# Which engine makes which features, and when GpSimd starts a group of them

## What was changed

`ON_POOL` is the number of pairs of each group whose feature GpSimd makes (2), `ON_DVE` that of VectorE (1 or 0). Before, GpSimd had pairs 0 and 1 and VectorE pair 2; now VectorE has pair 0 where it has one, and GpSimd the next two. ScalarE's pairs stay. VectorE makes the feature of a pair right behind the reduction of the same number c in the next group. GpSimd now waits for the reductions of the whole group where it waited for that of each pair. `place(m)` comes ahead of the features of the last group instead of behind them, and the waits on `placed` and `pool_feat` are set to that.

```diff
--- before.py
+++ after.py
@@ -1032,7 +1032,7 @@
             def _(dve):
                 def feature(m, j, gg, c, ahead=False):
 
-                    if ahead or ON_POOL[gg] <= c < ON_POOL[gg] + ON_DVE[gg]:
+                    if ahead or c < ON_DVE[gg]:
                         b, pair0 = slot_parts(m)
                         dve.tensor_scalar(feat[:, j, QUADS * gg + c, :], kT[:, bass.ds(b * N, N)],
                                           q2[:, bass.ds(pair0 + GROUPS * c + gg, 1)], 0.0,
@@ -1274,7 +1274,7 @@
                         if m or h:
                             pool.wait_ge(placed, 2 * m + h)
                         pool.wait_ge(lifted, (m + 1) * GT)
-                        made = min(m + 1, MB - 2) * sum(ON_POOL)
+                        made = min(m * sum(ON_POOL) + sum(ON_POOL[:-1]), (MB - 2) * sum(ON_POOL))
                         pool.wait_ge(pool_feat, made)
                         pool.tensor_copy(v[h * A:(h + 1) * A, :, :, h], sums[h * A:(h + 1) * A, j]).then_inc(placed, 1)
 
@@ -1290,17 +1290,17 @@
 
                     b, j = m // BB, m % 2
                     before = (m - 2) * sum(ON_POOL) + sum(ON_POOL[:gg])
-                    mine = range(ON_POOL[gg])
-                    if gg == 0 and m > 2:
-                        pool.wait_ge(placed, 2 * (m - 2))
+                    mine = range(ON_DVE[gg], ON_DVE[gg] + ON_POOL[gg])
                     if before == 0 or (m % BB == 0 and gg == 0):
                         if b > 1:
                             pool.wait_ge(pool_cut, before - BB * sum(ON_POOL))
                         pool.tensor_scalar(negq[:, b % 2, :], q2[:, b * N // 2:(b + 1) * N // 2], -1.0, None,
                                            ALU.mult).then_inc(negq_ready, 1)
                         pool.wait_ge(negq_ready, b + 1)
+                    if gg == GROUPS - 1:
+                        pool.wait_ge(placed, 2 * (m - 1))
+                    pool.wait_ge(reduced, (m - 2) * PAIRS + QUADS * (gg + 1))
                     for c in mine:
-                        pool.wait_ge(reduced, (m - 2) * PAIRS + QUADS * gg + c + 1)
                         at = m * PAIRS + GROUPS * c + gg
                         pool.tensor_scalar(feat[:, j, QUADS * gg + c, :], kT[:, b * N:(b + 1) * N], HUGE, negq[:, b % 2, at - b * N // 2:at - b * N // 2 + 1],
                                            ALU.min, ALU.max).then_inc(pool_cut, 1)
@@ -1314,9 +1314,12 @@
                     for gg in range(GROUPS):
                         if gg == LIFT_AT:
                             lift(m)
+                        if gg == GROUPS - 1 and m + 2 < MB:
+                            place(m)
                         if m + 2 < MB:
                             features(m + 2, gg)
-                    place(m)
+                    if m + 2 >= MB:
+                        place(m)
 
             @block.tensor
             def _(pe):
```

## The program it belongs to

```python
q = jnp.einsum('bnc,ac->bna', X, Wq)
k = jnp.einsum('bnc,ac->bna', X, Wk)
e = jax.nn.relu(_rho_signed_sqrt(q[:, :, None, :] + k[:, None, :, :]))   # sqrt(relu(q+k)+eps), nearly
scores = jnp.einsum('bija,a->bij', e, Wphi)
ex = jnp.exp(scores - max)
denom = jnp.sum(ex, axis=-1)
part1 = jnp.einsum('bij,bjc->bic', ex, Vy)
Ew = jnp.einsum('bij,bija->bia', ex, e)
part2 = jnp.einsum('bia,ca->bic', Ew, We_w) + We_b * denom[..., None]
return (part1 + part2) / (denom[..., None] + EPS_DEN)
```

## Baseline

| | before |
|---|---|
| time, median of 3 (lowest to highest) | 1449.18 us (1443.72 to 1449.21) |
| the profiled execution: time, span | 1449.18 us, 1447.5 us |
| mean granted TensorE clock | 0.966 |
| busy: PE, DVE, ACT, POOL | 1227.6, 1211.2, 1135.4, 888.7 us |
| chain that ended last | PE 30%, DVE 27%, issue 10% |

### One profiled run, no edit

How to read it: one execution, slowest core, us unless ns; L and a number is a source line. 1 busy time by engine, 2 the same in 40 slices (tenths; PEclk the granted TensorE clock), 3 DMA queues, 4 the chain that set the end, 5 groups by cost and what they waited for, 6 DMA issues and landing times.

```text
span 1447.5 us, 24958 instructions
## 1 busy us (share of the span) xinstructions
PE 1227.6 (85%) x6185; PEld 588.1 (41%) x6185; DVE 1211.2 (84%) x3409; ACT 1135.4 (78%) x1292; POOL 888.7 (61%) x1294
## 2 busy tenths in 40 slices
PE   3799888888864789998899888998889989899887
PEld 2477565665641233333333333333333333333333
DVE  4675777777565898999999999899999999999997
ACT  1665766676524899999999999998999999999950
POOL 1553632222200488888888888888888888888820
PEclk9999999999967899999999999999999999999998
DMA  5001100000000000000000100001000000000001
GB/s 184 9 11 21 24 7 0 0 1 1 1 0 19 15 20 19 19 29 25 18 18 18 29 25 18 18 18 29 25 18 18 19 28 25 18 18 23 29 22 33
DMA packets 38786, 31.66 MB, mean 22 GB/s; under 512 B 6150, under 2 KB 35609, under 8 KB 38738
## 3 DMA queue, kind: packets, MB, share of 16 engines
q1 hardware_dynamic: 37714, 29.76, 7.0%
q0 software_dynamic: 1024, 1.35, 0.6%
HBM read 29.10 MB, written 2.75 MB: 22 GB/s over the span
## 4 chain that ended last, share of the span: by engine, by line
PE 30%; DVE 27%; issue 10%; DVEq 2%; ACT 1%; ACTq 0%
DVE arena L1051 15%; PE ps L1328 9%; PE ps L1341 8%; DVE arena L1037 5%; PE ps L1405 4%; PE ps L1385 4%; DVE s L1083 3%; PE ps L1377 2%; PE ps L1359 2%; DVE x L1094 2%; DVE nmax L1043 1%; DVEq L1094 1%; DVE spread L1103 1%; ACT arena L1188 1%; DVEq L1050 1%
## 5 line engine op out<-in xcount | busy, mean ns | idle before, releaser
L1051 DVE SCALAR_TENSOR_TENSOR arena<-arena,ps 128x512 f32<-128x512 f32 x1024 | 664.9, 678 | 69.5 <-PE ps L1341 69.3
L1188 ACT ACTIVATE arena<-arena,eps 128x4096 f32<-128x4096 f32 x128 | 474.2, 3708 | 5.8 <-ACT arena L1176 5.4
L1305 POOL TENSOR_SCALAR arena<-kT,negq 128x512 f32<-128x512 f32 x480 | 343.9, 722 | 177.2 <-DVE arena L1051 168.0
L1341 PE MATMUL ps<-spread,sel 128*128 128x512 f16 x1024 | 357.4, 386 | 97.3 <-DVE arena L1051 91.1
L1311 POOL TENSOR_SCALAR arena<-arena,q 128x512 f32<-128x512 f32 x480 | 347.9, 735 | 22.4
L1341 PEld LDWEIGHTS ps<-spread,sel 128*128 128x128 f16 x1024 | 93.5, 97 | 488.3 <-DVE arena L1051 422.1
L1328 PE MATMUL ps<-arena,phi_cols 128*32 128x512 f32 x2048 | 273.7, 608 | 20.5 <-ACT arena L1188 20.5
L1176 ACT ACTIVATE arena<-kT,q 128x512 f32 (+1 forms) x330 | 217.0, 712 | 41.9 <-DVE arena L1051 41.9
L462 POOL TENSOR_SCALAR kT<-kT,region 128x512 f32<-128x512 f32 x128 | 88.7, 693 | 211.4 <-DVE region L587 210.8
L512 ACT ACTIVATE kT<-ps,region 128x512 f32<-128x512 f32 x128 | 87.8, 686 | 109.3 <-DVE region L582 107.8
L582 DVE TENSOR_REDUCE region<-ps 128x1 f32<-128x512 f32 x128 | 88.4, 690 | 83.5 <-PE ps L687 82.2
(11 more groups left out here) (196 smaller groups left out, 1743.7 us busy)
## 6 DMA issues: line engine op xcount, KB each, us to landing
wge<-in_e_wg SPq DMA_DIRECT2D x32, 256.0 KB, 2.7
w1e<-in_e_w SPq DMA_DIRECT2D x32, 128.0 KB, 2.1
w2e<-in_e_w SPq DMA_DIRECT2D x32, 128.0 KB, 2.1
w3e<-in_e_w SPq DMA_DIRECT2D x32, 128.0 KB, 2.1
region<-in_w SPq DMA_DIRECT2D x1, 2048.0 KB
out<-x SPq DMA_DIRECT2D x4, 256.0 KB, 2.8
region<-in_wqk SPq DMA_DIRECT2D x1, 512.0 KB, 5.2
region<-in_wv SPq DMA_DIRECT2D x1, 512.0 KB, 5.9
```

The lines of the kernel that those rows point to most:

```text
L1051: dve.scalar_tensor_tensor(feat[:, j, k, :], feat[:, j, k, :], 1.0, psB[:, k % BANKS, :], ALU.mult, ALU.mult, accum_out=sums[:, j, gg, c:c ...
L1188: act.activation(grp, grp, ACT.Sqrt, bias=eps[:]).then_inc(e_ready, 2)
L1305: pool.tensor_scalar(feat[:, j, QUADS * gg + c, :], kT[:, b * N:(b + 1) * N], HUGE, negq[:, b % 2, at - b * N // 2:at - b * N // 2 + 1], A ...
L1341: pe.matmul(psB[:, k % BANKS, :], sel[:, gg, c, :], spread[:, j, :], start=True, stop=True).then_inc(bc_done, 1)
```

## On the chip

The kernel now needs 1.2% more time.

The changed kernel takes 1464.59 us (median of 3, 1461.4 to 1467.53) against 1449.18: ratio 1.0118, interval 1.0069 to 1.0168. It is slower by 1.2%, clear of the noise, where 1445 us was forecast. The profiled execution of the changed kernel is not one of the three; it took 1470.05 us, and that of the kernel before 1449.18.

What follows compares the result with a forecast made beforehand. The prediction took VectorE, in turns with TensorE, to bound the steady part. It summed 30 tiles of 0.15 + 0.2 - 0.5 = -0.15 us to about -4 us, so 1445 us, range 1433 to 1460.

Steps and rivals of the forecast that it cites:

- The feature, made two reductions earlier in group 3, fills a wait for a broadcast: Group 3: VectorE's 0.83 us feature, made earlier, fills its 0.41 us wait for the third broadcast; gain 0.5 us a tile.
- may meet GpSimd less, as others take 0.5 us: Group 3: VectorE's moved feature, 0.83 us before, may collide less with GpSimd, since other features take 0.5 us.
- The lift comes 0 to 0.3 us late: Tile's end: GpSimd lifts the silu's tanh 0 to 0.3 us late for VectorE, counted as 0.15 us lost a tile.
- The feature moved in group 7 delays the start of the next tile by 0.2 us: Group 7: VectorE's feature moved ahead delays the broadcasts of the next tile's start, about 0.2 us lost.
- ScalarE's late root costs nothing: Groups 0 and 1: ScalarE's root starts a microsecond later, in front of ScalarE's idle time; nothing counted.
- The sum, about -4 us: Whole kernel: 30 tiles of 0.15 + 0.2 - 0.5 = -0.15 us, giving 1445 us.
- The other side: Lift 0.3 us late, tile's start costs 0.3, filled wait reappears: +0.3 us a tile net and more, 1459 us; slower 0.28.

## Looking back

### Why the prediction was wrong

The prediction said 1445 us, and the kernel took 1464.59, outside the range of 1433 to 1460. The cause: in these kernels VectorE's feature (a one-input float32 operation from SBUF to SBUF) doesn't run while a GpSimd instruction on a feature runs. Every feature that took 0.5 us or more in the tiles, 79 in the kernel before and 118 in the changed one, ended 0.27 to 0.29 us after the end of a GpSimd instruction; unhindered it takes 0.47. Where VectorE comes first, GpSimd's instruction ends late instead. The change made GpSimd start a group on the same reduction from which VectorE counts off to its feature, so in two places of nearly every tile the feature came just as GpSimd's second instruction began, and took 0.93 to 0.95 us where it had taken 0.50 and 0.49. Over the program the same 214 features cost 25.3 us more, and the second layer, from the start of its first reduction to the start of its last, grew by 20.4 us (954.1 to 974.5). With the features replaced, in both kernels, by a reduction of the same length that doesn't wait for GpSimd, the second layer took 935.9 us in the changed kernel and 941.2 in the one before: the loss was gone.

The Trainium skill, page "SBUF — State Buffer", section "SBUF: two separate sides", says that VectorE and GpSimd share a pair of ports as an exclusive lock, held for a whole instruction, when VectorE runs in a mode with two ports, or reads two SBUF inputs while GpSimd's instruction reads SBUF too. Which mode the feature runs in, no run here shows. That one engine waits for the other's whole instruction the traces bear out: a feature that came up at 968.09 us ended at 969.04, 0.27 us after the GpSimd instruction under way, and the split of the exponentials, with two SBUF inputs, took 1190 ns in place of 743 when GpSimd's wait for the whole group was put into the kernel before, alone.

Point by point:

- *The feature, made two reductions earlier in group 3, fills a wait for a broadcast: 0.5 us gained a tile.* Right. From the first reduction of group 3 to that of group 4 a tile got 0.47 us shorter. VectorE's wait of 0.41 us for the third broadcast there is gone. The second half of the sentence, that it "may meet GpSimd less, as others take 0.5 us", is the step that failed. Three of the four others took 0.5 us, the fourth 0.72, and the 0.5 us were the luck of their phase and not a property of theirs; moving them gave each its own new phase. This feature itself went from 0.83 to 0.90 us, and the ones in groups 4 and 6 from 0.50 and 0.49 to 0.93 and 0.95, +0.91 us a tile in the stretches around them. The sum had no term for that. The rows to see it lay in the timeline before: features of one shape took 0.47, 0.49, 0.50, 0.72 and 0.83 us in one tile.
- *The lift comes 0 to 0.3 us late.* It did not in the changed kernel, where VectorE was itself held up by its features just before; the stretch with both silus was as long as before (4.80 and 4.81 us). But the path was near. With two features moved so that they took 0.54 us, VectorE did wait 0.23 us for the lift, the feature behind it grew to 0.86 us, and nothing was gained (second layer 975.0 us). With the lift also put ahead of GpSimd's group the second layer fell to 956.4 us.
- *The feature moved in group 7 delays the start of the next tile by 0.2 us.* Right in size by luck, wrong in place and cause. Up to the first reduction of group 1 a tile is only 0.05 us longer. The other 0.17 us come from there to the first reduction of group 3, by the feature moved in group 1: it now lies ahead of the expert's product, so TensorE, which needs that product, waits for it (4.9 us in 12 tiles), its broadcasts come 0.18 us later, and VectorE waits 0.41 us for the first broadcast of group 3 in place of 0.17. So about half of the wait that the feature filled came back at the start of the same group.
- *ScalarE's late root costs nothing.* Right. It waited 1.30 us a tile for GpSimd. With the two features and the lift moved it still waited (14.8 us in 362 us, against 15.7), and the second layer was within 2.3 us of the kernel before.
- *The sum, about -4 us.* That is close to what the change gives without the meetings of the two engines, 5.3 us less, but its parts are not: with the stand-ins in both kernels the mean of 24 tiles gained 0.31 us in group 3, and lost 0.10 in group 7 and 0.03 in group 0. What put the forecast on the wrong side is the interaction that the sum had no term for.
- *The other side, slower by a late lift and a wait that only reappears, 1459 us.* The direction came true, by another cause. Its own terms also give more than it says: 0.3 for the lift and 0.3 for the start, less the 0.09 us that are left of the gain if the wait of 0.41 reappears, are about +0.5 us a tile, 1464 us. That this is near the measured time is chance, as VectorE never waited for the lift.

How the parts share the loss: the swap of the pairs and the early copy, without GpSimd's wait for the whole group, cost 1.5 us of the second layer; that wait, without them, 7.9 us, in part through 0.45 us a tile more for the split of the exponentials and longer waits for broadcasts, while its features were shorter (490 ns against 597). Together they cost 20.4. The effects don't add, since each combination is another set of phases.

Not settled: the kernel that keeps the true features and yet frees them of GpSimd wasn't tried, only one in which they are left out. How the 5.3 us are shared between VectorE's order and GpSimd's wait isn't known either. The lengths of the second layer come from one profiled execution of each kernel, so differences of 1 or 2 us between them are not shown to be real. With the two features and the lift moved, the features took 12.8 us less than in the changed kernel and the second layer 18.1 less, and by the whole times only 10 of 17 us were back; that gap is open.

### What to carry to other kernels

Where VectorE and GpSimd both work in SBUF, look at the spread of the durations of one VectorE form, not at its mean: 0.47 to 0.83 us for one shape was the sign that it waits for the other engine. If a change moves either of them, work out for each such instruction what GpSimd does at the new time; a wait that starts both engines from one event makes the same meeting in tile after tile. And after one engine's path is shortened, look what lies just behind it: here two features were made 0.8 us a tile shorter, and the second layer didn't change (975.0 us against 974.5) until the lift was moved too (956.4). And moving a short instruction ahead of another delays whoever waits for the other: the feature ahead of the expert's product cost 0.17 us a tile.

### What the runs showed of the hardware

- A feature of VectorE that has to wait ends 0.27 to 0.28 us after the GpSimd instruction under way, in the kernel before (948.31 after 948.03) and in the changed one (969.04 after 968.77). So it took 0.28 us more than GpSimd's instruction still had to run when it came up, and where that was under about 0.19 us (an estimate, 0.47 less 0.28) nothing was lost. It gets in between two GpSimd instructions that follow each other at once, and the second then ends late (1.52 us for the pair in place of 1.36).
- If it comes up as the next GpSimd instruction starts, as at 968.09 us, it waits for the whole of that one: coming up 0.26 us earlier made 0.54 us out of 0.95.
- A maximum over 306 columns of a float32 SBUF tensor took 452 to 470 ns in all 150 places of both kernels, beside GpSimd's stream, and the multiplication that reads one operand from PSUM kept its 677 ns: neither showed a wait.
- The first layer moves by up to 11 us between profiles (the first reduction of the second layer started between 473.4 and 484.3 us in eight of them), which hides effects of this size in the whole time but not in the length of a stage.
